# The first two blocks of a macaron layer: another order of loads, adds, mixes and gates, and no identity products at the start

## The edit

- SyncE asks for tiles 4 and 5 when the first chunk of wr has landed (before: all of tiles 4 to 7 when six chunks of wr had), and for tiles 6 and 7 when six chunks of wr have landed.
- GpSimd starts the wk chunks in another order among the first tiles' powers, and two tiles must have landed first; the four adds of block 0 follow each other, and the powers for tiles 8 to 11 come after them.
- r has four buffers for blocks 0 to 3 (before: for block 0), and the sigmoid's wait for an add is looser accordingly.
- DVE in block 1: statistics of tiles 8 to 11, then of tiles 0 to 3 after block 0, then gate, difference, gate, xk and xr of block 2 in full, and only then the statistics of tiles 12 to 15, 4 and 5, and the gates of tiles 2 and 3 of block 1.
- ScalarE in block 0: normalizes tiles 4, 5 and 6 before the first sigmoid. In block 1: one normalization between the relus and three after them; before, four lay between them.
- Tiles 6 and 7 are transposed after 18 products of v of block 0 (before: 24).
- The products of the identity with itself before and between the first transposes (60, 16, 8 and 32) are gone.

```diff
     def r_buf(n, m):
-        return r_first[m - 2] if n == 0 and m >= 2 else ff(n)["r"][m % 2]
+        return r_first[m - 2] if n < 4 and m >= 2 else ff(n)["r"][m % 2]
...
     def sp_ffn1(e):
         for t in range(4):
             sp_x(e, t)
-        for k in range(6):
+        e.wait_ge(wr_ld[0], 16)
+        for t in (4, 5):
+            sp_x(e, t)
+        for k in range(1, 6):
             e.wait_ge(wr_ld[k], 16)
-        for t in range(4, 8):
+        for t in (6, 7):
             sp_x(e, t)
...
-        pool_add(e, 0, 0)
-        pool_rstd1(e, 8)
-        pool_rstd1(e, 9)
-        pool_add(e, 0, 1)
-        pool_rstd1(e, 10)
-        pool_rstd1(e, 11)
-        pool_add(e, 0, 2)
+        for m in range(4):
+            pool_add(e, 0, m)
+        for t in range(8, 12):
+            pool_rstd1(e, t)
...
-        for c in range(4):
+        for c in range(3):
             e.wait_ge(wv_ld[c], 16)
...
         for m in range(4):
-            pe_warm(e, (60, 16, 8, 0)[m])
             pe_turn(e, m)
-        pe_warm(e, 32)
         pe_block0(e)
...
         for t in range(8, 12):
             dve_stats1(e, t)
-        dve_stats2(e, 0)
-        dve_stats2(e, 1)
+        for t in range(4):
+            dve_stats2(e, t)
+        dve_gate(e, 1, 0)
+        dve_diff_all(e, 2)
+        dve_gate(e, 1, 1)
+        dve_xk(e, 2, 0, 8)
+        dve_xr(e, 2, 0, 8)
+        dve_edge(e, 2)
         for n in range(1, NB):
...
+            else:
                 dve_stats1(e, 12)
                 dve_stats1(e, 13)
             for m in range(2):
...
         if o >= 4:
-            e.wait_ge(add_done, o - 1 if o >= 6 else o - 3)
+            e.wait_ge(add_done, o - 1 if o >= 18 else o - 3)
...
+        for t in range(4, 7):
+            act_norm1(e, t)
         act_gate(e, 0, 0)
-        act_norm1(e, 4)
         act_gate(e, 0, 1)
-        act_norm1(e, 5)
+        act_norm1(e, 7)
         act_gate(e, 0, 2)
         act_gate(e, 0, 3)
-        act_norm1(e, 6)
-        act_norm1(e, 7)
         for n in range(1, NB):
             for oc in range(8):
                 act_relu(e, n, oc)
-                if n == 1 and oc in (3, 5):
-                    act_norm1(e, oc + 5)
-                    act_norm1(e, oc + 6)
+                if n == 1 and oc == 6:
+                    act_norm1(e, 8)
...
+            else:
+                for t in range(9, 12):
+                    act_norm1(e, t)
+                act_gate(e, 1, 0)
+                act_gate(e, 1, 1)
+                for t in range(4):
+                    act_norm2(e, t)
+                act_gate(e, 1, 2)
+                act_gate(e, 1, 3)
                 act_norm1(e, 12)
                 act_norm1(e, 13)
-            act_norm2(e, 4 * n)
-            act_gate(e, n, 3)
+                act_norm2(e, 4)
```

More of the change, by code:

```diff
@@ L359, in sp_keys @@
             for m in (2, 3):
-                wait_emptied(e, ("v", 0, m))
-            e.wait_ge(add_done, 4)
+                wait_emptied(e, ("v", 3, m))
+            e.wait_ge(add_done, 16)
         elif t // 4 == 6:
@@ L533, in pool_ffn1 @@
         e.wait_ge(half_set, 1)
-        e.wait_ge(x_ld[0], 16)
-        for k in range(4):
+        for k in range(2):
+            e.wait_ge(x_ld[k], 16)
+        for k in range(2):
             pool_weights(e, "wk", F1["wk"], k, wk_ld[k])
         pool_rstd1(e, 0)
-        for k in range(4, 6):
+        for k in range(2, 4):
             pool_weights(e, "wk", F1["wk"], k, wk_ld[k])
@@ L541, in pool_ffn1 @@
         pool_rstd1(e, 2)
-        for k in range(6, 8):
+        pool_weights(e, "wk", F1["wk"], 4, wk_ld[4])
+        pool_rstd1(e, 3)
+        for k in range(5, 8):
             pool_weights(e, "wk", F1["wk"], k, wk_ld[k])
-        pool_rstd1(e, 3)
         for k in range(8):
@@ L550, in pool_ffn1 @@
             pool_rstd1(e, t)
-        pool_add(e, 0, 0)
-        pool_rstd1(e, 8)
-        pool_rstd1(e, 9)
-        pool_add(e, 0, 1)
-        pool_rstd1(e, 10)
-        pool_rstd1(e, 11)
-        pool_add(e, 0, 2)
+        for m in range(4):
+            pool_add(e, 0, m)
+        for t in range(8, 12):
+            pool_rstd1(e, t)
         for n in range(1, NB):
-            pool_add(e, n - 1, 3)
+            if n > 1:
+                pool_add(e, n - 1, 3)
             if n == 1:
@@ L627, in pe_turn @@
         t.then_inc(h, 1)
-    def pe_warm(e, k):
-        for _ in range(k):
-            e.matmul(bank(7)[:, 0:128], ident[:], ident[:], start=True, stop=True)
     def mm_k(e, n, oc, c, b):
@@ L698, in pe_block0 @@
         pe_turn(e, 7)
-        for c in range(4, LEAD):
+        for c in range(3, LEAD):
             e.wait_ge(wv_ld[c], 16)
@@ L978, in dve_ffn1 @@
                 dve_gate(e, n - 1, 3)
-            dve_stats2(e, 4 * n - 2)
-            dve_stats2(e, 4 * n - 1)
-            if n > 1:
+                dve_stats2(e, 4 * n - 2)
+                dve_stats2(e, 4 * n - 1)
                 dve_stats1(e, 4 * n + 8)
                 dve_stats1(e, 4 * n + 9)
[L984 to L994, removed]
+                if n + 1 < NB:
+                    dve_diff_all(e, n + 1)
+                    dve_xk(e, n + 1, 0, 8)
+                    dve_xr(e, n + 1, 0, 5)
+                dve_gate(e, n, 0)
+                if n + 1 < NB:
+                    dve_xr(e, n + 1, 5, 8)
+                dve_gate(e, n, 1)
+                if n + 1 < NB:
+                    dve_edge(e, n + 1)
+            else:
                 dve_stats1(e, 12)
@@ L1170, in act_ffn1 @@
                 act_relu(e, n, oc)
-                if n == 1 and oc in (3, 5):
-                    act_norm1(e, oc + 5)
-                    act_norm1(e, oc + 6)
[L1174 to L1180, removed]
+                if n == 1 and oc == 6:
+                    act_norm1(e, 8)
             if n > 1:
+                act_norm2(e, 4 * n - 2)
+                act_norm2(e, 4 * n - 1)
+                act_gate(e, n, 0)
+                act_gate(e, n, 1)
                 act_norm1(e, 4 * n + 8)
                 act_norm1(e, 4 * n + 9)
-            act_gate(e, n, 2)
-            if n == 1:
+                act_gate(e, n, 2)
+                act_norm2(e, 4 * n)
+                act_gate(e, n, 3)
+            else:
[7 more added lines that the diff above has]
+                act_gate(e, 1, 3)
                 act_norm1(e, 12)
                 act_norm1(e, 13)
-            act_norm2(e, 4 * n)
-            act_gate(e, n, 3)
+                act_norm2(e, 4)
             act_norm1(e, 4 * n + 10)
```

## What the kernel has to compute

```python
def ffn(x, W_r, W_k, W_v, mu_r, mu_k):
    x_prev = shift_by_one_token(x)                 # zeros ahead of the first token
    xr = mu_r * x + (1 - mu_r) * x_prev
    xk = mu_k * x + (1 - mu_k) * x_prev
    r = sigmoid(xr @ W_r.T)
    k = xk @ W_k.T
    return r * (square(relu(k)) @ W_v.T)

x = x + 0.5 * ffn(layernorm(x), ...)
x = x + causal_attention(layernorm(x), w_q, w_k, w_v, w_o)   # 16 heads are named, one of 1024 is used
x = x + 0.5 * ffn(layernorm(x), ...)               # the same weights as the first
```

## Where the time went without the edit

| | before |
|---|---|
| median of 3 runs | 1452.82 us |
| profiled execution, its own time | 1448.23 us |
| its span, slowest of 8 cores (core 2) | 1446.7 us (all cores 1441.4 to 1446.7) |
| PE busy | 1417.7 us (98%) |
| DVE busy | 687.1 us (47%) |
| ACT busy | 524.0 us (36%) |
| POOL busy | 374.5 us (26%) |
| chain that ended last, PE's share | 89% |
| idle of PE put down to a releaser, first 230 us | 23.0 us in 13 waits |

### One profiled run, no edit

How to read it: one execution, slowest core, us unless ns; L and a number is a source line. 1 busy time by engine, 2 the same in 40 slices (tenths; PEclk the granted TensorE clock), 3 DMA queues, 4 the chain that set the end, 5 groups by cost and what they waited for, 6 DMA issues and landing times.

```text
span 1446.7 us, 20762 instructions; the slowest of 8 cores (1441.4 to 1446.7 us)
## 1 busy us (share of the span) xinstructions
PE 1417.7 (98%) x6772; PEld 653.9 (45%) x6772; DVE 687.1 (47%) x1287; ACT 524.0 (36%) x852; POOL 374.5 (26%) x450
## 2 busy tenths in 40 slices
PE   7888999999999999999999999999999999999998
PEld 4433444444444444444444444444444444444443
DVE  6488888862300013433533435354566655544442
ACT  2356455544222224231332233333334433333322
POOL 4065555444400000000111111111233333223331
PEclk9999999999999999999999999999999999999999
DMA  9747665537750001443434434553587373344421
GB/s 174 179 120 190 172 159 138 146 82 142 160 93 0 0 1 21 96 118 73 110 91 98 103 89 104 127 139 97 132 199 232 147 196 98 126 139 146 147 102 74
DMA packets 205513, 172.13 MB, mean 119 GB/s; under 512 B 170448, under 2 KB 170448, under 8 KB 205408
## 3 DMA queue, kind: packets, MB, share of 16 engines
q1 hardware_dynamic: 179632, 92.05, 26.6%
q0 software_dynamic: 25312, 78.66, 20.1%
q10 hardware_dynamic: 464, 0.11, 0.0%
HBM read 92.38 MB, written 58.75 MB: 104 GB/s over the span
## 4 chain that ended last, share of the span: by engine, by line
PE 89%; DVE 4%; DMA 3%; POOL 2%; issue 1%; ACT 0%; DVEq 0%; SPq 0%; POOLq 0%; ACTq 0%
PE ps L809 15%; PE ps L828 15%; PE ps L649 14%; PE ps L642 13%; PE ps L636 13%; PE ps L798 8%; PE ps L786 8%; PE ps L773 4%; DMA xs<-x 1%; DMA wr<-wr 1%; DVE bn L871 1%; DVE xr L899 1%; POOL xs L512 1%; DVE xk L899 1%; DVE r L955 0%
## 5 line engine op out<-in xcount | busy, mean ns | idle before, releaser
L828 PE MATMUL ps<-V,pT 128*128 128x512 bf16 x1056 | 233.1, 379 | 0.0
L809 PE MATMUL ps<-K,Q 128*128 128x512 bf16 (+3 forms) x1152 | 233.1, 361 | 0.0
L649 PE MATMUL ps<-wv,relu 128*128 128x512 bf16 x1008 | 227.2, 384 | 4.7 <-ACT relu L1135 2.6
L636 PE MATMUL ps<-xk,wk 128*128 128x512 bf16 x1024 | 226.1, 381 | 5.4 <-ACT r L1142 2.1
L642 PE MATMUL ps<-wr,xr 128*128 128x512 bf16 x1024 | 226.1, 379 | 0.6 <-ACT r L1142 0.6
L1214 ACT ACTIVATE pc<-ps,nmax 128x512 bf16<-128x512 f32 (+1 forms) x144 | 93.7, 652 | 272.8 <-DVE nmax L1023 187.1
L809 PEld LDWEIGHTS ps<-K,Q 128*128 128x128 bf16 x1152 | 110.6, 98 | 122.1
L636 PEld LDWEIGHTS ps<-xk,wk 128*128 128x128 bf16 x1024 | 100.3, 98 | 128.2 <-issue 9.2
L828 PEld LDWEIGHTS ps<-V,pT 128*128 128x128 bf16 x1056 | 102.3, 98 | 120.8
L649 PEld LDWEIGHTS ps<-wv,relu 128*128 128x128 bf16 x1008 | 99.4, 99 | 127.1 <-issue 12.1
L642 PEld LDWEIGHTS ps<-wr,xr 128*128 128x128 bf16 x1024 | 100.2, 98 | 121.6 <-issue 1.1
(11 more groups left out here) (66 smaller groups left out, 1148.2 us busy)
## 6 DMA issues: line engine op xcount, KB each, us to landing
x<-S_x SPq DMA_DIRECT2D x64, 512.0 KB, 4.1
xs<-x SPq DMA_DIRECT2D x32, 512.0 KB, 4.8
S_x<-xs POOLq DMA_DIRECT2D x32, 512.0 KB, 3.3
S_x<-x POOLq DMA_DIRECT2D x32, 512.0 KB, 4.3
out<-x POOLq DMA_DIRECT2D x30, 512.0 KB, 3.6
S_n<-xn POOLq DMA_DIRECT2D x32, 256.0 KB, 5.8
wk<-wk POOLq DMA_DIRECT2D x16, 256.0 KB, 7.4
wr<-wr POOLq DMA_DIRECT2D x16, 256.0 KB, 8.9
```

Source lines behind the costliest of these rows:

```text
L636: return e.matmul(bank(b), c3(F["wk"], 1024)[:, c, 128 * oc:128 * oc + 128], c3(F["xk"])[:, c, :], start=(c == 0), stop=(c == 7))
L649: t = e.matmul(bank(b + h), c3(F["relu"])[:, c, 128 * m:128 * m + 128], c3(F["wv"], 1024)[:, c, 512 * h:512 * h + 512], start=(c == 0), st ...
L809: t = e.matmul(bank(p)[:, 0:w], q3[:, k, 128 * (i % 4):128 * (i % 4) + 128], K[:, c, k, 0:w], start=(k == 0), stop=(k == 7 and c < len(wid ...
L828: t = e.matmul(bank(p + h), c3(pT[g % RING], 128)[:, j, :], V[:, 4 * c + j, 512 * h:512 * h + 512], start=(a == 0 and j == 0), stop=(a == ...
```

## Forecast, written ahead of the run

PE's products were taken to bound the kernel, so only early idle and half-clock time could be won: 0 to 4 us before block 1 plus 4 to 6 us in it, 4 to 10 us in all; 1446 us, between 1437 and 1453.

## Measured

Run time went up by 0.59%.

The kernel became slower: 1456.68 us (median of 20 runs) against 1447.03 us of the kernel before beside it. These medians lie 9.65 us apart; the ratio that is given with its interval, 1.0059 (95%: 1.0048 to 1.0070), makes it 8.5 us (0.59% of 1447), and the profiles show 8.8.

The account below looks back on a forecast made before the run.

Parts of the forecast that it names:

- the waits of the matmul engine in block 1: Block 1: the 2.59 us wait for squares, 1.8 us of slow products and small bank waits go; net gain 4 to 6 us.
- a new wait of 4 to 6 us: Half way through k of block 2: banks wait for gates of tiles 2 and 3, behind both mixes and six statistics (11.3 us).
- putting the four adds in a row costs nothing: GpSimd's adds of block 0: the prediction names no cost for their new order and gives no size.
- tile 6 decides when v of block 0 starts: Block 0: first sigmoid waits for tile 6's normalization; v starts between 53 and 56 us, giving 0 to 4 us for block 1's start.
- the cold start: First k without identity products: half clock for a while costs some 2.6 us, mostly hidden because PE idled ahead of v anyway.
- nothing after r of block 2 changes: Rest of the kernel: the whole gain of 4 to 10 us comes early, and nothing after it changes.
- The way to the other side: Blocks 0 to 2: tile 6 lands no earlier; late sigmoid, cold start and gate wait outweigh block 1's saving, 1456 us; slower 0.08.

## Review

### Why the prediction was wrong

The measured cause first: the change lost 8.5 us by its ratio of 1.0059 (medians 1456.7 against 1447.0 us) because it left VectorE's in-order queue as the one thing that sets when block 2 can go on, and made that queue begin 3.5 us later and last 5.0 us longer. (A gate is VectorE's product r*v, which empties the banks of PSUM that the matmul engine needs next; a mix makes an eighth of xk or xr of the next block. The queue is counted from the first gate of block 0 to the end of the gates of tiles 2 and 3 of block 1: 64.8 against 59.8 us.) After the change, the chain that ended last runs through VectorE alone from 76.6 to 138.0 us. Two parts of the change do this. ScalarE's first sigmoid of block 0 was put behind the normalization of tile 6, which hangs on a late load; with the four sigmoids put ahead of it the loss fell from 0.59% to 0.19%. And GpSimd's four adds of block 0 were put in a row, just where VectorE mixes: eight mixes took 12.37 us instead of 5.38; with the adds apart again the queue was 2.8 us shorter and the loss 0.38%. With both undone the kernel ran at 0.9997 of the time before.

- *That the waits of the matmul engine in block 1 would be won (4 to 6 us net, of 10.3 us lost between k of block 1 and r of block 2).* This is the step that failed. From k of block 1 to r of block 2 it took 71.2 us instead of 65.9 (medians over the cores): 5.3 us lost in place of 4 to 6 won. The waits did go: the 2.59 us for the squares and the 1.8 us of slow products behind it are not in the profile after. From k of block 1 to k of block 2 the matmul engine took 44.3 us instead of 48.4, so 4.1 us were won there. But the waits had been slack in front of VectorE's queue: inside k of block 2 the matmul engine now waited 11.1 us for a gate, and 2.0 us more were lost at half clock behind that wait (9.10 us for 32 products instead of 7.07). With that gate moved ahead of the statistics the wait only moved to a relu (9.4 us) and the kernel was still 0.49% slower than before: the work behind the relu hangs on the same queue.
- *That a new wait of 4 to 6 us would come from the gates, which now stand behind both mixes and six statistics.* They did, but they had stood there before the change too; nothing about that order was new. The prediction priced the six statistics (11.3 us) and the wait, and did not add up the queue ahead of them. The wait was 11.1 us; but its length is no measure of the loss, for with both parts undone it was still 11.1 us in a kernel that was level with the one before.
- *That putting the four adds in a row costs nothing.* The prediction did not price it. In the trace of the kernel before, three mixes that met one add had taken 4.16 us, where three that met none take about 2.1 (five take 3.40). It was the row to price the new order by: some 2 us for each of three adds, where the measured price was 7 us for the three. With fills that read nothing in the place of the adds, the mixes took 5.39 us and VectorE's stretch shrank by 6.5 us, all orders unchanged.
- *That tile 6 decides when v of block 0 starts, between 53 and 56 us, and that block 1 begins 0 to 4 us earlier.* The mechanism was right as far as it went, and the size was wrong in sign. The statistics of tile 6 began at 49.97 us (47 to 50 were estimated), v started at 56.35 us but only for two products; the next waited to 58.72 us for the third sigmoid, which stood behind tile 7 and had been overlooked. VectorE's first gate came 3.5 us later (72.81 against 69.31 us, medians) instead of up to 4 us earlier, and so did k of block 1.
- *That the cold start, the first products at half clock, is mostly hidden.* So the profile after reads: the first 64 products took 15.79 us instead of 13.97, and the matmul engine then idled 3.37 us for the sigmoid anyway. It was not run by itself. With the sigmoids moved ahead there was no such idle time, and the loss still fell to 0.19%.
- *That nothing after r of block 2 changes.* Right: 1306.9 us before, 1307.1 after.
- *The way to the other side that was named, a late first sigmoid with a cold start and late gates, 1456 us.* That the time is within 1 us of it is luck. The prediction started from 1452.82 us, the median of three runs, and so meant a loss of some 3 us; beside the change the kernel before took 1447.03 us, and the loss was 8.5. The late sigmoid was in it, the adds among the mixes were not, and late gates were no news. It was the less likely case, since the waits of the matmul engine had been booked as a gain first.

What stays open: whether the new order, without its two faults, can gain. With both undone VectorE's stretch was 62.1 us against 59.8 before, so that the earlier start (66.74 against 69.31 us) was eaten up. The traces show where: two adds of block 1, at 99.81 and 103.36 us, now fall among the xk mixes of block 2, which take 9.43 us instead of 5.40, while the xr mixes of block 2, which met one of these adds before, take 2.2 us less. No kernel with these two adds moved was run.

### What to carry to other kernels

When one engine waits for another's in-order queue, add up that queue from its first entry to the entry that frees the buffer. Here only what shortened or advanced this sum counted, and the waits removed ahead of it came back as a longer wait behind it. Moving a GpSimd add next to VectorE operations with two inputs in SBUF had a price on VectorE, here about the length of each add (7.0 us for three of 2.4): look in the trace for a place where the two already met. An operation that waits for a late load should not stand in an in-order queue ahead of operations that free buffers.

### What the runs showed of the hardware that was not expected

Mixes with two SBUF inputs (0.74 us) took 2.9 to 3.4 us when a GpSimd add of 2.36 us ran; beside GpSimd's fills of tiles of the same size (0.97 us each) eight of them took 5.39 us, as they do alone (5.38).

Without identity products the first k products ran slowly, though the column of the granted clock reads 1.00 in both kernels there. The stretches of after, and under them of before (us, PE, PEld, DVE, ACT, POOL busy (count), granted clock, DMA share, GB/s):

```profile
22.00:28.00 6.00, 5.52 (x18) 2.13 (x19) 5.39 (x9) 0.00 (x0) 5.50 (x11) 1.00 1.04 154
```

```profile
21.00:28.00 7.00, 7.00 (x33) 3.13 (x32) 6.27 (x10) 0.00 (x0) 3.77 (x8) 1.00 1.06 166
```

18 products in 5.52 us are 0.31 us each, 33 in 7.00 us are 0.21. One by one, the products of after start 0.43 us apart up to 25.9 us and 0.22 us apart from 26.2 us on, so some nine of them ran at the 1.2 GHz level. The trace's first record of the clock, at full level, lies at 26.19 us; ahead of it the column has nothing to go by and reads 1.00. At the start of a kernel the pace of the products is to be read, not the column. The Trainium skill, "TensorE: Matmul & The Clock Gate", section "What's actually happening", says that the throttled clock is the default and activity releases it; the slow first products agree, and the column does not show it.
